# Expert tiles at fixed places, with two tiles shared by four experts each, in a one-core transformer block

**Trace summary.** The page is one execution under the profiler, slowest core; times in us unless marked ns, Lnnn a source line. Parts: engine busy times, 40 slices in busy tenths (PEclk is TensorE's granted clock), DMA queues, the critical chain, the costliest instruction groups (busy, mean ns, idle before and its releaser), DMA issues.

```text
span 508.6 us, 7202 instructions
## 1 busy us (share of the span) xinstructions
PE 434.0 (85%) x2056; PEld 225.2 (44%) x2057; DVE 282.3 (56%) x511; ACT 194.4 (38%) x341; POOL 100.2 (20%) x91
## 2 busy tenths in 40 slices
PE   0990696898999999999998978589999999999981
PEld 0560263222222222424222335357777777777751
DVE  6577689587878887698884116512323323232310
ACT  1136410576676767575667941001111111110100
POOL 6252430111111110010060021602112121212111
PEclk9996597799999999999899997589999999999987
DMA  6137674194939361000021159412121212212004
GB/s 214 66 104 155 130 121 111 51 286 153 309 122 306 121 205 31 0 2 0 2 74 54 33 203 294 176 38 32 31 31 31 31 32 31 40 31 31 10 12 103
DMA packets 24452, 48.42 MB, mean 95 GB/s; under 512 B 4240, under 2 KB 17808, under 8 KB 22576
## 3 DMA queue, kind: packets, MB, share of 16 engines
q0 software_dynamic: 7824, 30.23, 20.7%
q1 hardware_dynamic: 16032, 16.35, 12.7%
q10 hardware_dynamic: 576, 1.58, 1.0%
HBM read 30.44 MB, written 18.70 MB: 97 GB/s over the span
## 4 chain that ended last, share of the span: by engine, by line
PE 66%; DVE 9%; DMA 9%; SPq 5%; issue 4%; ACT 3%; POOL 2%; POOLq 1%; DVEq 0%; ACTq 0%
PE psum L1048 61%; DMA mem<-parts_d 3%; DVE mem L755 3%; PE psum L1321 2%; DMA parts_d<-mem 2%; SPq L372 2%; ACT mem L628 2%; SPq L367 2%; DMA mem<-mem 1%; DMA mem<-x 1%; SPq L380 1%; PE psum L1291 1%; PE psum L1168 1%; DVE mem L845 1%; DMA xg_d<-mem 1%
## 5 line engine op out<-in xcount | busy, mean ns | idle before, releaser
L1048 PE MATMUL psum<-mem 128*32 128x512 f32 (+11 forms) x1800 | 406.7, 468 | 39.1 <-DMA mem<-parts_d 15.7
L1048 PEld LDWEIGHTS psum<-mem 128*128 128x128 f32 (+7 forms) x1800 | 192.6, 144 | 228.9 <-issue 98.1
L755 DVE TENSOR_REDUCE mem<-psum 128x1 f32<-128x1024 f32 x128 | 152.9, 1219 | 37.7 <-PE psum L1048 35.6
L628 ACT ACTIVATE mem<-psum 128x512 f32<-128x512 f32 x256 | 138.0, 605 | 88.8 <-PE psum L1048 86.1
L549 POOL DMA_INDIRECT sum_d<-mem x20 | 31.1, 1554 | 139.9 <-ACT mem L654 133.1
L648 ACT ACTIVATE mem<-psum 128x688 f32<-128x688 f32 x20 | 14.9, 743 | 107.9 <-PE psum L1048 107.9
L1029 DVE COPY mem<-mem 128x2 uint32<-128x2 uint32 x19 | 3.2, 169 | 62.8 <-DMA sum_d<-mem 62.8
L1016 DVE COPY mem<-psum 128x512 f32<-128x512 f32 x20 | 13.8, 692 | 38.7 <-PE psum L1321 37.1
L654 ACT ACTIVATE mem<-psum,mem 128x256 f32<-128x256 f32 x20 | 9.5, 473 | 48.3 <-PE psum L1048 48.3
L499 POOL DMA_DIRECT2D xg_d<-mem x9 | 8.1, 898 | 86.8 <-PE psum L1048 86.8
L1321 PE MATMUL psum<-mem 128*128 128x128 f32 (+1 forms) x120 | 17.3, 282 | 5.4 <-DVE mem L1010 5.4
(11 more groups left out here) (120 smaller groups left out, 191.6 us busy)
## 6 DMA issues: line engine op xcount, KB each, us to landing
mem<-gate_up POOLq DMA_DIRECT2D x8, 1376.0 KB, 8.4
xg_d<-mem POOLq DMA_DIRECT2D x8, 1032.0 KB, 6.8
mem<-down POOLq DMA_DIRECT2D x4, 1024.0 KB, 8.0
parts_d<-mem SPq DMA_DIRECT2D x12, 256.0 KB, 2.5
mem<-parts_d SPq DMA_DIRECT2D x24, 128.0 KB, 4.2
mem<-parts_d SPq DMA_DIRECT2D x48, 64.0 KB, 2.2
mem<-xg_d SPq DMA_DIRECT2D x20, 129.0 KB, 2.0
mem<-down POOLq DMA_DIRECT2D x2, 704.0 KB, 15.3
```

Of the source, the lines that this page charges most:

```text
L628: nc.scalar.activation(prob[:, t % 8], psum[:, score_bank(n, t)], ACT.Exp, scale=HD ** -0.5).then_inc(exp_ready, 1)
L755: V.tensor_reduce(mx[:, par, k:k + 1], banks(2 * (k % 2), 2), AX.X, ALU.max).then_inc(max_ready, 1)
L1048: return nc.tensor.matmul(*a, **k)
```

**Old kernel.**

- median of 3 runs: 513.32 us (511.92 to 514.02)
- profiled execution: 510.48 us, span 508.6 us
- TensorE busy: 434.0 us (85%)
- VectorE, ScalarE, GpSimd busy: 282.3, 194.4, 100.2 us
- mean granted TensorE clock: 0.927 of full speed
- indirect additions into `sum_d`: 20

**Computes.**

```python
x = L0_attn_hidden_states                       # 1 x 1024 x 256
x = x + attn(_layernorm(x), Wq, Wk, Wv, Wo, gate)
xf = _layernorm(x).reshape(-1, 256)
logits = xf @ router_w.T                        # 1024 x 8
top_v, top_i = jax.lax.top_k(logits, 2)
probs = jax.nn.softmax(top_v, axis=-1)
combine = jnp.sum(jax.nn.one_hot(top_i, 8) * probs[..., None], axis=1)
g = jnp.einsum('th,efh->etf', xf, gate_w)       # F = 688
u = jnp.einsum('th,efh->etf', xf, up_w)
y = jnp.einsum('etf,ehf->eth', silu(g) * u, down_w)
return x + jnp.einsum('te,eth->th', combine, y)
```

**Patch.** Where a tile is, which expert it has and in what order it comes is fixed when the kernel is built: 8 tiles "A" (rows 0 to 127 of each expert, first half's tokens alone), 2 tiles "M", then 8 tiles "B" (rows 128 to 255). The second half's rows of an expert start at row max(first count, 128). A tile "M" takes rows 256 to 287 of four experts, 32 rows of each, and multiplies each group of 32 rows by its own expert's weights. A token can be twice in such a tile, so its rows are added in two steps. Experts with more than 288 rows get their remaining tiles from a loop behind all others, one after the other, which is skipped if there are none. Rows of no token carry the number of a row behind the output. Further, the second exponential of the router's softmax goes from ScalarE to GpSimd (as a power of e), down's weights are partly loaded earlier, and tile 1's gate and up stand between the second half's router products on TensorE.

```diff
+UR = 32
+PER = P // UR
+CAP = 2 * P + UR
+TILES = [("A", e) for e in range(E)] + [("M", m) for m in range(E // PER)] + [("B", e) for e in range(E)]
...
+            def load_xg(t):
+                kind, e = TILES[t]
+                if kind == "M":
+                    for j in range(PER):
+                        row = (PER * e + j) * T + 2 * P
+                        sp.dma_start(xg[UR * j:UR * j + UR, t % 2], xg_d[row:row + UR, :]).then_inc(xg_in[t % 2], 16)
+                else:
+                    row = e * T + (P if kind == "B" else 0)
+                    sp.dma_start(xg[:, t % 2], xg_d[row:row + P, :]).then_inc(xg_in[t % 2], 16)
...
             sp.wait_ge(v_staged, UNITS)
-            sp.wait_ge(early_ready, 2)
             sp.wait_ge(scattered[0], 16 * K * 4)
...
+            for t in range(2, len(TILES)):
+                if t == 3:
+                    start_sum(1)
+                if t == E:
+                    sp.wait_ge(scattered[1], 16 * K * 4)
+                sp.wait_ge(xgT_ready, t - 1)
+                load_xg(t)
...
+            def add_y(t):
+                if t:
+                    pool.wait_ge(y_added, 16 * adds(t - 1))
+                pool.wait_ge(y_ready, t + 1)
+                for k in range(K if shared(t) else 1):
+                    if k:
+                        pool.wait_ge(y_added, 16 * adds(t) - 16)
+                    pool.indirect_dma_start(
+                        out=sum_d, out_offset=bass.IndirectOffsetOnAxis(ap=token_y[:, meta_slot(t), k:k + 1], axis=0),
+                        in_=yt[:, t % 2], in_offset=None, compute_op=ALU.add).then_inc(y_added, 16)
+            pool.wait_ge(sct_ps, LAST)
+            load_down((0, 1, 2, 4))
             pool.wait_ge(sct_ps, ALL)
-            for c, (o, n) in enumerate(zip(FO, FB)):
-                pool.dma_start(dn[0:n, c], dn_d[o:o + n]).then_inc(dn_in, 16)
+            load_down((3, 5))
             reciprocal_root(slice(4, 8), 6)
+            second_exp(1)
...
-            def columns(par, e, chunks):
+            def columns(par, es, chunks):
                 for c in chunks:
                     for b in range(HB):
-                        ins = mm(psum[:, c, 0:FN], xgT[:, par, b], gu[:, e, b, c * FN:(c + 1) * FN],
-                                 start=(b == 0), stop=(b == HB - 1))
+                        for j, e in enumerate(es):
+                            r = slice(0, P) if len(es) == 1 else slice(UR * j, UR * j + UR)
+                            ins = mm(psum[r, c, 0:FN], xgT[:, par, b, r], gu[:, e, b, c * FN:(c + 1) * FN],
+                                     start=(b == 0), stop=(b == HB - 1), skip_group_check=len(es) > 1)
                 return ins
+            def products(par, es):
+                for c, n in enumerate(FB):
+                    for j, e in enumerate(es):
+                        r = slice(0, P) if len(es) == 1 else slice(UR * j, UR * j + UR)
+                        ins = mm(psum[r, 6, 0:H], hidT[0:n, par, c, r], dn[0:n, c, e], start=(c == 0),
+                                 stop=(c == len(FB) - 1), skip_group_check=len(es) > 1)
+                return ins
...
-            turn_x(1, 1)
-            pe.wait_ge(early_ready, 2)
-            pe.wait_ge(gu_in, 16 * (E - 1))
-            e0 = load_expert(0)
-            columns(0, e0, (0, 1))
+            turn_x(1)
+            gate_up(0)
             post(1, "xn2T", 2)
             post(1, "xn2T", 3)
+            gate_up(1, (0, 1))
             post(1, "logits", 0)
-            columns(0, e0, (2,))
+            gate_up(1, (2, 3))
             post(1, "rank", 0)
-            columns(0, e0, (3,)).then_inc(gu_ps, 1)
+            turn_x(2)
+            turn_hidden(0)
+            pe.wait_ge(dn_in, 16 * len(FB))
+            down(0)
+            turn_hidden(1)
+            for t in range(2, len(TILES)):
+                gate_up(t)
+                if t + 1 < len(TILES):
+                    turn_x(t + 1)
+                down(t - 1)
+                turn_hidden(t)
+            down(len(TILES) - 1)
+            pe.wait_ge(more_ready, 2)
+            some = pe.value_load(more_i[0:1, 0:1], min_val=0, max_val=1)
+            more = pe.value_load(more_i[0:1, 1:2], min_val=0, max_val=NMORE)
+            with pe.If(some):
+                with pe.Fori(0, NMORE) as i:
+                    with pe.If_lt(pe.to_reg(i), more):
+                        ...
```

More of the change, by code:

```diff
@@ L177, in block_kernel @@
         slot = keep(2, K, 4, dt=U32)
[L178 to L188, removed]
-        delta = keep(E)
[L190 to L197, removed]
+        e_base = keep(4)
+        low = keep(E)
+        rows = keep(E)
+        base_1 = keep(E)
+        cmp_j = keep(E, MORE)
+        tau = keep(NMORE, E)
+        tau_n = keep(NMORE, E)
+        delta = keep(E)
+        ex_f = keep(NMORE)
+        ex_n = keep(NMORE)
+        ex_r = keep(NMORE)
+        ex_i = keep(NMORE, dt=I32)
+        row_i = keep(NMORE, dt=I32)
+        more_f = keep(1)
+        more_i = keep(2, dt=I32)
+        meta = keep(2, 3)
+        off = keep(3)
+        weight_y = keep(4)
+        token_y = keep(4, K, dt=U32)
         assert at[0] <= WORDS, at[0]
@@ L250, in block_kernel @@
             ("xgT_ps", "xgT_ready", "gu_ps", "silu_ready", "hid_ready"))
-        hidT_ps, hidT_ready, y_ps, y_ready, y_taken, y_added = (sem(n) for n in
-            ("hidT_ps", "hidT_ready", "y_ps", "y_ready", "y_taken", "y_added"))
+        hidT_ps, hidT_ready, y_ps, y_ready, y_added = (sem(n) for n in
+            ("hidT_ps", "hidT_ready", "y_ps", "y_ready", "y_added"))
         out_done = sem("out_done")
@@ L335, in block_kernel, with shared, experts, loads @@
             STEPS + 25: ("weights", 0), STEPS + 29: ("slots", 0), STEPS + 31: ("slots", 1),
-            STEPS + 33: ("early", 0), STEPS + 35: ("early", 1), STEPS + 37: ("early", 2)}.items()}
+            STEPS + 33: ("base", 0)}.items()}
+        def shared(t):
+            return TILES[t][0] == "M"
+        def experts(t):
+            kind, e = TILES[t]
+            return range(PER * e, PER * e + PER) if kind == "M" else (e,)
+        def loads(t):
+            return sum(PER if shared(n) else 1 for n in range(t % 2, t + 1, 2))
+        def adds(t):
+            return sum(K if shared(n) else 1 for n in range(t + 1))
+        def meta_slot(t):
+            return 2 + t if t < 2 else t % 2
         def place(i, t):
@@ L425, in _ @@
             sp.wait_ge(v_staged, UNITS)
-            sp.wait_ge(early_ready, 2)
             sp.wait_ge(scattered[0], 16 * K * 4)
[L428 to L441, removed]
+            load_xg(0)
+            load_xg(1)
+            for t in range(2, len(TILES)):
[5 more added lines that the diff above has]
+                load_xg(t)
+            sp.wait_ge(more_ready, 2)
+            some = sp.value_load(more_i[0:1, 0:1], min_val=0, max_val=1)
+            more = sp.value_load(more_i[0:1, 1:2], min_val=0, max_val=NMORE)
+            sp.wait_ge(y_added, 16 * adds(len(TILES) - 1))
+            with sp.If(some):
+                with sp.Fori(0, NMORE) as i:
+                    with sp.If_lt(sp.to_reg(i), more):
+                        row = sp.value_load(row_i[0:1, bass.ts(i, 1)], min_val=0, max_val=E * T)
+                        sp.dma_start(xg[:, 0], xg_d[bass.ds(row, P), :]).then_inc(more_in, 16)
+                        sp.wait_ge(more_added, 16 * i + 16)
+                        sp.sem_inc(more_done, 1)
             sp.dma_start(out_d.rearrange("o (p n) h -> p (o n h)", p=P),
@@ L544, in _ @@
             pool.wait_ge(sum_init, 48)
[L545 to L562, removed]
+            for t in range(len(TILES)):
+                add_y(t)
+            pool.wait_ge(more_ready, 2)
+            some = pool.value_load(more_i[0:1, 0:1], min_val=0, max_val=1)
+            more = pool.value_load(more_i[0:1, 1:2], min_val=0, max_val=NMORE)
+            with pool.If(some):
+                with pool.Fori(0, NMORE) as i:
+                    with pool.If_lt(pool.to_reg(i), more):
+                        pool.wait_ge(more_yt, i + 1)
+                        pool.sem_inc(more_taken, 1)
+                        pool.indirect_dma_start(
+                            out=sum_d, out_offset=bass.IndirectOffsetOnAxis(ap=token_y[:, 0, 0:1], axis=0),
+                            in_=yt[:, 0], in_offset=None, compute_op=ALU.add).then_inc(more_added, 16)
         @block.scalar
@@ L657, in _ @@
[L657 to L673, removed]
+            def silu(par):
+                return nc.scalar.activation(act_g[:, par].rearrange("p (b c) -> p b c", b=2), psum[:, 0:2, 0:FN], ACT.Silu)
+            def weigh(par, slot):
+                return nc.scalar.activation(yt[:, par], psum[:, 6, 0:H], ACT.Copy,
+                                            scale=weight_y[:, slot:slot + 1])
@@ new lines, in _ @@
+            for t in range(len(TILES) + 1):
+                if t < len(TILES):
+                    act.wait_ge(gu_ps, t + 1)
```

(232 more changed lines are left out.)

162 lines of the change are left out of this document (48 added, 114 removed).

**Estimate beforehand.** TensorE was taken to set the pace in the expert part, 8.1 to 8.2 us per tile. Gains 16.4 - 3 + 11.5 + 2, about 27 us, less up to 1 us, took 513.3 to 486 us, range 477 to 498.

**Outcome.** Change in run time: -6.8%.

The changed kernel takes 478.09 us (median of 4 runs, 477.44 to 480.01) against 513.67 us (4 runs, 511.92 to 515.13): 0.9319 of the time, 95% interval 0.9284 to 0.9354, or 35.6 us less. The forecast was 486 us with a range of 477 to 498.

The account below looks back on a forecast made before the run.

Parts of the forecast that it names:

- the three sources of the gain: Two tiles less (16.4 us), an earlier third tile at the entry (11 to 12 us), no tile loops and run-time loads (about 2 us).
- three terms of the sum: Shared tiles' extra cost (3 us), the entry's gain (11.5 us), and tile loops and run-time loads saved (2 us).
- VectorE's chain still holds up the entry: At the entry, with the first scatter done by then, VectorE's chain was to be the one wait left.
- Two tiles less: Expert part: 18 tiles instead of 20, each 8.1 to 8.2 us on TensorE, saving 16.4 us.
- Four matmuls of 32 columns side by side: Shared tiles: the four run side by side, some 0.2 us lost per group over 14 groups; 3 us for both tiles.
- The extra additions of shared tiles hide behind TensorE: Expert part: the shared tiles' extra additions were to hide behind TensorE's work; no cost was given.
- The entry: First to third tile's gate and up: third starts near 331 instead of 342.55, 11 to 12 us earlier, partly half clock.
- The end and the run-time loads: Tile loops and run-time loads go, about 2 us at the end; new branch and its loads cost up to 1 us.
- The way to slower: Experts overflowing 288 rows: each extra tile serial, about 22 us; two give 530 us; chance of slower 0.06.

**Why the prediction was right, and what it mis-sized.**

The time was forecast at 486 us (477 to 498) and is 478.1, 8 us under the forecast and 1 us above the lower end of the range. The direction and the three sources of the gain were right; three terms of the sum were mis-sized, and two statements were false: that the extra additions hide, and that VectorE's chain still holds up the entry. That the time lies in the range is in part luck: the two shared tiles cost 2.7 us more than forecast, the entry gave 5.9 us more, and the row of tiles and the end 3.7 us more.

**The main cause.** Two things make most of the 35.6 us. First, the early tiles need only the first half's tokens. In the kernel before, the third tile had to wait for the second half's routing and scatter; with that wait put back alone the kernel took 493.0 us instead of 478.1, 14.9 us more. Second, 18 tiles run instead of 20. With 20 full tiles at fixed places, and all else as changed (this kernel leaves out the rows above 256 of four experts), it took 490.4 us, 12.3 us more. With both put back it took 504.1 us, so 26.1 of the 35.6 us are these two. In the stretches read from the traces the rest shows as 6.2 us at the entry, 1.7 in the row of tiles and 1.5 at the end. For the row of tiles, 17 steps took 141.6 us with tiles worked out at run time and 137.7 at fixed places. Of the 6.2 us some 4.7 are the order of TensorE's work as the traces show it: before, down of tile 0 and a turn stood behind the third tile's waiting turn, so 6.0 us lay between that turn and the tile's gate and up, against 1.3 us with both put back. No run changed this order alone, and the other 1.5 us were not taken apart.

**Two tiles less: right.** The forecast priced a tile at 8.1 to 8.2 us of TensorE, 16.4 for two, from the chain of waits. Fixed tiles without idle time took 8.10 us each.

**Four matmuls of 32 columns side by side: right, and cheaper than thought.** The forecast took this from the attention's products and allowed 3 us for the two shared tiles. Its own working, 0.2 us for each of 14 groups, gives 2.8 us a tile and 5.6 for both, not 3; it gave each tile 1 to 2 us without saying why. Their 64 gate and up records took 4.76 us against 4.63 for 16 full ones, down 2.77 against 2.59, with 0.15 us in the turn behind gate and up: 0.9 us for both tiles. That the tiles cost 5.7 us in all, near 5.6, is chance: the rest is the wait told next. The Trainium skill, "TensorEngine Tiling (Array Packing)", Theoretical Speedup, gives up to 4 times for a dimension of at most 32; four times the matmuls in 1.03 times the time agree. The same page, Key Properties, says that a change of the tiling mode drains TensorE. The turn behind such a group took 0.37 us instead of 0.22, which would fit; no run separates a drain from another cause.

**"The extra additions of shared tiles hide behind TensorE": false.** This step failed; the forecast gave it no price and no reason. GpSimd's additions run one after the other, and the first shared tile's two took 8.4 us together (3.65 and 4.47 with 0.27 between), a little more than a tile's 8.1. That rate was not what held TensorE up, but the places were: VectorE may take a tile's weight and row numbers only when the additions of two tiles back are done, since there are two places for them, and VectorE's next products stand behind that. The first shared tile's second addition landed too late: TensorE idled 2.84 us, and the next gate and up took 6.26 us instead of 4.63. With four places the stretch from the third tile to the last fell from 127.2 to 122.6 us, and no idle time was left in it; the kernel's time went from 478.1 to 475.9, with intervals that overlap. The two shared tiles thus cost 5.7 us in all (127.2 us for 15 steps, where 15 ordinary ones of 8.10 us are 121.5), not 3, and mostly not for the reason given.

A token can be in a shared tile twice, so such a tile's rows are added in two steps. On this the Trainium skill, "DMA: Bandwidth & Descriptors", Rules for kernel authors, says that row numbers must be unique within one scattering addition, as of repeated ones only one lands. No run here put a token twice into one addition.

**The entry: right in kind, too small.** The forecast moved the third tile 11 to 12 us forward: VectorE's chain was to be the one wait left, with part of the work at half clock, some 24 us from the first tile's gate and up to the third's. The third tile came 17.4 us earlier (the stretch fell from 35.55 to 18.14 us), and neither that wait nor the half clock was left: TensorE was busy for 16.8 of the 18.14 us, waited for 1.3 us, and was granted the full clock, where it had been idle for 10 us and was granted 0.70 of 2.4 GHz. VectorE's product of tile 0 no longer stands behind the second half's routing: it came 5.4 us after the first gate and up instead of 18.6. When the wait for the second scatter was put back alone, TensorE idled 9.70 us and the next gate and up took 7.48 us instead of 4.63.

**The end and the run-time loads: too small.** The forecast gave them 2 us, less up to 1 us for the new branch. The end became 1.7 us shorter and the row of tiles 4.0 us faster for the same 17 tiles. About 2.0 us of the 4.0 are a pause ahead of the last tile, where TensorE in the kernel before left its loop over pairs of tiles (12 rounds, 3 of them skipped) and took a branch; the rest is a tenth of a microsecond per tile. The end's 1.7 us come from the clock behind that pause: the next 28 records took 9.17 us, against 7.23 without a pause.

**The way to slower: real, but priced too low.** The forecast named experts with more than 288 rows, at 22 us per extra tile from load to addition. No expert had that many here. With one such tile forced the kernel took 509.8 us, 31.7 more, and nearly the whole gain was gone. The part that was priced came near: 19.4 us from the load's issue to the addition's (473.99 to 493.37), 23.0 with the 3.6 us until the addition landed. What the sum left out is some 8 us from there to the store (504.79), likely the 15 rounds of the loop that are skipped; in the kernel before, 3 skipped rounds and a branch stand in a pause of 1.97 us. No run had a shorter loop, so this cause is not shown.

**What to carry to other kernels.**

When a stage waits for late data only because its tiles are cut in the order of the whole, cut some tiles from the early data: here that was worth as much as doing fewer tiles (14.9 and 12.3 us). Filled gaps also bring back the clock, so price the idle time and the slow records behind it together. Small remainders of several groups can share one tile by groups of 32 columns for a few per cent of a tile. Before saying that a slower consumer hides, count the places in every buffer between it and the busy engine, not only its rate; and price the rare path that fixed places need, with its empty rounds, since the inputs decide whether it runs.

**What the runs showed of the hardware.**

- Four interleaved matmuls of 32 columns cost 1.03 times one of 128 in float32 at 344 columns (4.76 against 4.63 us per 8 products), and 1.07 at 256 (2.77 against 2.59 us).
- A wait of 2.84 us on TensorE was followed by 1.6 us of loss in the next 16 records (6.26 us instead of 4.63), one of 9.70 us by 2.9 us (7.48). In the kernel before a pause of 1.97 us was followed by 1.9 us of loss in the next 28 records (9.17 us instead of 7.23). So the lower clock cost between 0.3 of the wait and nearly the wait again.
- An indirect addition of 128 rows of 1 KB held the chain for 3.4 to 4.5 us (3.65 and 4.47 us in the chain shown above, 3.41 us for the last but one).
